# A two-layer Perceiver on one core: another chunk order and two DMA queues at the start, a four-slot ring in the second scan, and the second layer's mask added by VectorE

## The diff under test

- The 128-row chunk of the context comes first, not last. It and the first three matrices are loaded from ScalarE's DMA queue, the rest from SyncE's; the constants are loaded in two parts. TensorE runs ten 512-column bf16 products of zeros at the start, and ScalarE runs a small exponential at the start. GpSimd fills the ones of the value array ahead of its first power.
- Layer 1's scan uses four slots instead of three. Its values are projected in 7 groups of up to eight tiles instead of 13 of up to four, each group in a slot of the same ring.
- In layer 1's pass B TensorE adds no mask. VectorE adds a transposed bf16 mask to the scores in PSUM and writes them to SBUF, from where ScalarE takes the exponential. The tiles of a pair lie interleaved by head within a bank, in both layers.
- VectorE converts the mask, and a second transposed copy of it, in layer 0's pass B; GpSimd converts nothing. Layer 0's open-latent product is issued inside pass B.

```diff
...
-CHUNKS = [(a, min(a + W, S)) for a in range(0, S, W)]
+CHUNKS = [(0, T)] + [(a, a + W) for a in range(T, S, W)]
...
 K1_BANKS = (6, 4, 3, 6, 4, 6, 6, 2, 3, 6, 6, 4, 6)
-CTX_PIECES = [(0, W), (W, 3 * W), (3 * W, 7 * W), (7 * W, S)]
+CTX_PIECES = [(0, T), (T, T + 2 * W), (T + 2 * W, T + 6 * W), (T + 6 * W, S)]
 MH = S // 2
 NA = 2 * (2 * (NC - 1) + 1)
+FIRST_CONS = D + HG
+NWARM = 10
+V8 = [(t, min(t + 2 * VT, NT)) for t in range(0, NT, 2 * VT)]
...
+A1_PLACE, V1_PLACE = [], []
+_at = 0
+for _n in range(NA):
+    A1_PLACE.append(_at)
+    _at += 1
+    if _n % 6 == 3 and len(V1_PLACE) < len(V8):
+        V1_PLACE.append(_at)
+        _at += 1
+assert len(V1_PLACE) == len(V8)
...
-CONS, NCON = columns((("ident", D), ("fold", L), ("head", NH), ("hmask", HG), ("sel", 3 * 2 * (HD + 1)), ("lat", 2 * L),
+CONS, NCON = columns((("ident", D), ("hmask", HG), ("fold", L), ("head", NH), ("sel", 3 * 2 * (HD + 1)), ("lat", 2 * L),
                       ("cos2", HD), ("nsin", HD // 2), ("sin", HD // 2), ("iota", E1),
...
+        mask_t = sb("mask_t", [128, NT * L], BF16)
+        open_scores = b1[:, :, :].rearrange("p a n -> p (a n)").rearrange("p (b n) -> p b n", b=2)
...
+        def scan_bank(l, n):
+            return 2 * (A1_PLACE[n] % 4) if l else slot_bank(n)
...
             sp.dma_start(x[:, :], x_in).then_inc(x_in_sem, 16)
-            sp.dma_start(cons[:, :], cons_in).then_inc(cons_in_sem, 16)
-            sp.dma_start(mats[:, 0:3 * D], mats_in[:, 0:3 * D]).then_inc(first_mats_sem, 16)
+            sp.dma_start(cons[:, 0:FIRST_CONS], cons_in[:, 0:FIRST_CONS]).then_inc(first_cons_sem, 16)
             for n, (a, b) in enumerate(CTX_PIECES):
-                sp.dma_start(ctx_all[:, a:b], ctx_t[:, a:b]).then_inc(ctx_in[n], 16)
+                if n >= 1:
+                    sp.dma_start(ctx_all[:, a:b], ctx_t[:, a:b]).then_inc(ctx_in[n], 16)
+                if n == 1:
+                    sp.dma_start(cons[:, FIRST_CONS:], cons_in[:, FIRST_CONS:]).then_inc(cons_in_sem, 16)
             sp.dma_start(mats[:, 3 * D:], mats_in[:, 3 * D:]).then_inc(mats_sem, 16)
...
-            sp.wait_ge(mask_ready, 4)
+            sp.wait_ge(mask_ready, 3)
+            sp.dma_start(mask_raw[:, 0, :], mask_cols).then_inc(raw_in[0], 16)
+            sp.wait_ge(mask_ready, 5)
             sp.dma_start(w12, f0w12).then_inc(w0_sem, 16)
...
-            sp.wait_ge(v_ps, 2 * NC)
+            sp.wait_ge(v_ps, NC + len(V8))
...
             nc.gpsimd.memset(neg_half[:, :], -0.5).then_inc(pool_const, 1)
+            nc.gpsimd.memset(vall[:, :].rearrange("p (n d) -> p n d", d=HD + 1)[:, :, HD:HD + 1], 1.0).then_inc(v_ones_ready, 1)
             pool.wait_ge(pool_const, 1)
             power(0)
-            nc.gpsimd.memset(vall[:, :].rearrange("p (n d) -> p n d", d=HD + 1)[:, :, HD:HD + 1], 1.0).then_inc(v_ones_ready, 1)
-            for n in range(4):
-                half, part = n // 2, n % 2
-                pool.wait_ge(raw_in[n % 2], 16 * NRG * (n // 2 + 1))
-                nc.gpsimd.tensor_scalar(mask_add[:, half, part * MH:(part + 1) * MH], mask_raw[:, n % 2, :],
-                                        0.0, MASKED, ALU.is_equal, ALU.mult).then_inc(mask_ready, 1)
             for n in range(1, 6):
...
+            def take_v8(g):
+                a, b = V8[g]
+                bank = 2 * (V1_PLACE[g] % 4)
+                act.wait_ge(v_ps, NC + g + 1)
+                nc.scalar.activation(
+                    vall[:, a * NV:b * NV].rearrange("p (n d) -> p n d", d=HD + 1)[:, :, 0:HD],
+                    PS[:, bank:bank + 2, :].rearrange("p b n -> p (b n)")[:, 0:(b - a) * D].rearrange("p (n d) -> p n d", d=HD),
+                    ACT.Copy).then_inc(v_ready, 1)
             def exps(l):
                 for n in range(NB):
-                    act.wait_ge(s_ps, NB * l + n + 1)
+                    b = slot_bank(n)
+                    w = W if n // 2 < NT // 2 else W // 2
+                    if l:
+                        act.wait_ge(masked_ready, n + 1)
+                        src = open_scores[:, n % 2, 0:2 * w].rearrange("p (b n) -> p b n", b=2)
+                    else:
+                        act.wait_ge(s_ps, n + 1)
+                        src = PS[:, b:b + 2, 0:w]
                     if n >= PRING:
                         act.wait_ge(pv_done, NB * l + n - PRING + 1)
-                    b = slot_bank(n)
-                    w = W if n // 2 < NT // 2 else W // 2
-                    nc.scalar.activation(probs[:, n % PRING, :].rearrange("p (b n) -> p b n", b=2)[:, :, 0:w], PS[:, b:b + 2, 0:w],
+                    nc.scalar.activation(probs[:, n % PRING, 0:2 * W].rearrange("p (b n) -> p b n", b=2)[:, :, 0:w], src,
                                          ACT.Exp, scale=SCALE).then_inc(p_ready, 1)
...
-            act.wait_ge(cons_in_sem, 16)
+            act.dma_start(mats[:, 0:3 * D], mats_in[:, 0:3 * D]).then_inc(first_mats_sem, 16)
+            a, b = CTX_PIECES[0]
+            act.dma_start(ctx_all[:, a:b], ctx_t[:, a:b]).then_inc(ctx_in[0], 16)
+            act.wait_ge(zeros_ready, 1)
+            nc.scalar.activation(table_probe[:, :], zeros_b[:, 0:1], ACT.Exp).then_inc(table_ready, 1)
             take_k(0, 0)
-            pass_a(0)
+            pass_a()
...
-            pass_a(1)
+            for g in range(len(V8)):
+                take_v8(g)
...
-                    c, p = f // 2, f % 2
-                    b = slot_bank(n)
+                    c, p = (f + 1) // 2, (f + 1) % 2
+                    b = scan_bank(l, n)
                     dve.wait_ge(a_ps, NA * l + n + 1)
-                    if c < NC - 1:
+                    if c > 0:
...
+            def mask_scores():
+                for n in range(NB):
+                    tiles = min(2, NT - 2 * (n // 2))
+                    b = slot_bank(n)
+                    dve.wait_ge(s_ps, NB + n + 1)
+                    if n >= 2:
+                        dve.wait_ge(p_ready, NB + n - 1)
+                    w = HG * L * tiles
+                    nc.vector.tensor_tensor(
+                        out=open_scores[:, n % 2, 0:2 * w].rearrange("p (r a x) -> p r a x", r=2, a=HG),
+                        in0=PS[:, b:b + 2, 0:w].rearrange("p r (a x) -> p r a x", a=HG),
+                        in1=mask_t[:, None, None, 2 * L * (n // 2):2 * L * (n // 2) + L * tiles].to_broadcast([128, 2, HG, L * tiles]),
+                        op=ALU.add).then_inc(masked_ready, 1)
+            def convert_masks():
+                for n in range(4):
+                    half, part = n // 2, n % 2
+                    dve.wait_ge(raw_in[n % 2], 16 * NRG * (n // 2 + 1))
+                    nc.vector.tensor_scalar(mask_add[:, half, part * MH:(part + 1) * MH], mask_raw[:, n % 2, :],
+                                            0.0, MASKED, ALU.is_equal, ALU.mult).then_inc(mask_ready, 1)
+                dve.wait_ge(raw_in[0], 16 * (2 * NRG + 1))
+                nc.vector.tensor_scalar(mask_t[:, :], mask_raw[:, 0, :], 0.0, MASKED, ALU.is_equal, ALU.mult).then_inc(mask_ready, 1)
...
+            nc.vector.memset(zeros_b[:, :], 0.0).then_inc(zeros_ready, 1)
             dve.wait_ge(x_in_sem, 16)
             layernorm(0)
+            dve.wait_ge(first_cons_sem, 16)
+            queries(0)
             dve.wait_ge(cons_in_sem, 16)
-            queries(0)
             later_constants()
             maxima(0)
             shift_parts(0)
+            convert_masks()
             open_latents()
             finish(0)
             add_projected(0)
...
             queries(1)
             maxima(1)
             shift_parts(1)
+            mask_scores()
...
+            def ring_free(place):
+                scores = sum(1 for q in A1_PLACE if q <= place - 4)
+                values = sum(1 for q in V1_PLACE if q <= place - 4)
+                if scores > 0:
+                    pe.wait_ge(a_used, NA + scores)
+                if values > 0:
+                    pe.wait_ge(v_ready, NC + values)
...
+            def project_v8(g):
+                bank = 2 * (V1_PLACE[g] % 4)
+                ring_free(V1_PLACE[g])
+                for t in range(*V8[g]):
+                    k = t - V8[g][0]
+                    ins = nc.tensor.matmul(PS[:, bank + k // VT, k % VT * D:(k % VT + 1) * D], ctx_all[:, t * T:(t + 1) * T], mat["wv1"],
+                                           start=True, stop=True)
+                ins.then_inc(v_ps, 1)
...
             def fill_a(l, c, p):
                 a, b = CHUNKS[c]
-                f = 2 * c + p
-                banks = [slot_bank(2 * f + j // 2) + j % 2 for j in range(NRG)]
+                f = max(2 * c - 1, 0) + p
+                banks = [scan_bank(l, 2 * f + j // 2) + j % 2 for j in range(NRG)]
                 heads = [p] if b - a == W else [0, 1]
                 n = b - a
-                if f >= 1:
-                    pe.wait_ge(a_used, NA * l + 2 * f - 1)
+                if l:
+                    ring_free(A1_PLACE[2 * f + 1])
+                elif f >= 1:
```

(103 more changed lines are left out.)

## The computation

```python
# x (64,128), ctx (6272,128), mask (64,6272) int32; norm = layer norm
q = norm(x) @ wq0 ; k, v = ctx @ wk0, ctx @ wv0        # 16 heads of 8
x = x + softmax(q k^T * 8**-0.5) v @ wo0 + bo0         # layer 0: no mask
x = x + rope_self_attention(norm(x))
x = x + top1_of_8_experts(norm(x))
q = norm(x) @ wq1 + bq1 ; k, v = ctx @ wk1 + bk1, ctx @ wv1 + bv1
x = x + softmax(masked(q k^T * 8**-0.5, mask)) v @ wo1 + bo1
x = x + self_attention(norm(x)) @ wout1 + bout1
x = x + top2_of_16_plus_2_shared_experts(norm(x))
```

## Where the time went without the edit

| | |
|---|---|
| median of the runs | 369.7 us |
| the profiled execution, its own time | 370.45 us |
| its span | 368.7 us |
| mean granted TensorE clock | 0.954 |
| busy: PE, DVE, ACT, POOL | 303.1, 176.5, 136.1, 48.0 us |

### One profiled run, no edit

One profiled execution on the slowest core, in us unless ns is written; L12 is line 12 of the kernel. 1 busy time (PEld: TensorE's weight loads), 2 busy tenths in 40 slices (PEclk: granted clock), 3 DMA queues, 4 the chain that ended last, 5 costly groups with the idle time before them and its releaser, 6 DMA issues.

```text
span 368.7 us, 9080 instructions
## 1 busy us (share of the span) xinstructions
PE 303.1 (82%) x4193; PEld 170.3 (46%) x4195; DVE 176.5 (48%) x267; ACT 136.1 (37%) x173; POOL 48.0 (13%) x16
## 2 busy tenths in 40 slices
PE   2889889859999998899766767757999999957796
PEld 1333343436666664336333423335666666623233
DVE  3699999997000003633688878880000000043544
ACT  0222222228888882232101101115576677500220
POOL 2009999600000000000000000000000000000000
PEclk9999999969999999989999999999999999965599
DMA  7995762290000000000000000029600000000000
GB/s 222 411 215 115 159 141 51 60 396 2 4 4 2 4 2 2 0 0 2 2 0 2 0 0 3 0 66 438 272 4 4 2 4 4 2 0 2 0 0 5
DMA packets 2551, 23.95 MB, mean 65 GB/s; under 512 B 465, under 2 KB 721, under 8 KB 1234
## 3 DMA queue, kind: packets, MB, share of 16 engines
q1 hardware_dynamic: 2514, 23.37, 19.8%
HBM read 23.34 MB, written 0.03 MB: 63 GB/s over the span
## 4 chain that ended last, share of the span: by engine, by line
PE 54%; DVE 22%; ACT 14%; issue 8%; DMA 1%; POOL 0%; SPq 0%; POOLq 0%; DVEq 0%; ACTq 0%
DVE row_max L410 16%; PE PS L709 13%; ACT probs L312 13%; PE PS L764 12%; PE PS L752 5%; PE PS L703 4%; PE PS L759 3%; PE PS L677 3%; PE PS L957 2%; PE PS L780 1%; PE PS L976 1%; DMA region<-ctx_t 1%; PE PS L911 1%; PE PS L890 1%; PE PS L967 1%
## 5 line engine op out<-in xcount | busy, mean ns | idle before, releaser
L410 DVE TENSOR_REDUCE row_max<-PS 128x2 f32<-128x1024 f32 x96 | 113.2, 1221 | 18.9 <-PE PS L709 17.8
L312 ACT ACTIVATE probs<-PS 128x1024 f32<-128x1024 f32 (+1 forms) x100 | 95.1, 1004 | 42.7 <-PE PS L764 42.6
L709 PE MATMUL PS<-kall,qa 32*128 32x512 f32 (+1 forms) x416 | 54.8, 600 | 9.0 <-DVE row_max L410 7.2
L780 PE MATMUL PS<-probs,vall 128*9 128x64 f32 (+1 forms) x1568 | 53.9, 277 | 0.0
L764 PE MATMUL PS<-qa,kall 32*128 32x256 f32 x784 | 52.9, 385 | 0.0
L780 PEld LDWEIGHTS PS<-probs,vall 128*9 128x9 f32 (+1 forms) x1568 | 36.0, 99 | 25.5 <-issue 9.1
L295 ACT ACTIVATE vall<-PS 128x512 f32<-128x512 f32 (+1 forms) x26 | 14.9, 573 | 86.9 <-PE PS L686 86.9
L276 POOL TENSOR_SCALAR mask_add<-region 128x3136 bf16<-128x3136 int32 x4 | 43.0, 10773 | 22.1 <-DMA region<-mask_in 22.1
L764 PEld LDWEIGHTS PS<-qa,kall 32*128 32x128 f32 x784 | 37.8, 191 | 2.8
L266 POOL TENSOR_TENSOR rstd<-var_eps,neg_half 64x1 f32<-64x1 f32 x6 | 3.3, 546 | 272.3 <-DVE var_eps L367 272.3
L444 DVE COPY o_sb<-PS 128x256 f32<-128x256 f32 x4 | 1.5, 418 | 71.6 <-PE PS L780 71.6
(11 more groups left out here) (159 smaller groups left out, 191.6 us busy)
## 6 DMA issues: line engine op xcount, KB each, us to landing
region<-mask_in SPq DMA_DIRECT2D x16, 392.0 KB, 12.2
region<-f1w SPq DMA_DIRECT2D x1, 4608.0 KB, 14.6
region<-f0w SPq DMA_DIRECT2D x1, 4096.0 KB, 13.4
region<-f1w SPq DMA_DIRECT2D x1, 2304.0 KB, 20.1
region<-ctx_t SPq DMA_DIRECT2D x1, 1344.0 KB, 10.8
region<-ctx_t SPq DMA_DIRECT2D x1, 1024.0 KB, 8.0
b<-b_in SPq DMA_DIRECT2D x1, 1024.0 KB, 14.6
mats<-mats_in SPq DMA_DIRECT2D x1, 780.0 KB
```

What stands on the lines that cost most here:

```text
L312: nc.scalar.activation(probs[:, n % PRING, :].rearrange("p (b n) -> p b n", b=2)[:, :, 0:w], PS[:, b:b + 2, 0:w], ACT.Exp, scale=SCALE).th ...
L410: nc.vector.tensor_reduce(out=row_max[:, p, 2 * s:2 * s + 2, c], in_=PS[:, b:b + 2, :], axis=AX.X, op=ALU.max).then_inc(a_used, 1)
L709: ins = nc.tensor.matmul(PS[:, banks[j], i * n:(i + 1) * n], qa[rg(j), h * 2 * L:(h + 1) * 2 * L], kall[rg(j), a:b], start=not l, stop=Tru ...
L780: ins = nc.tensor.matmul(PS[RG * g:RG * g + m, 6, W // 2 * s + ha * L:W // 2 * s + hb * L], vall[:, t * NV + (HG * j + ha) * (HD + 1):t * ...
```

## Forecast, written ahead of the run

No engine is full for long; short cycles between two engines set each stage. 369.7 less 4 (start), 6 (second scan) and 1 (second pass B) gave 358.7 us; predicted 358.5, between 352 and 364.

## Timing with the edit

The kernel now needs 2.5% less time.

| | before | after |
|---|---|---|
| median of the runs (us) | 370.21 | 362.3 |
| lowest to highest | 369.64 to 373.97 | 359.54 to 362.37 |
| ratio, with its 95% interval | | 0.9746 (0.9701 to 0.9791) |
| span of the profiled execution | 368.7 | 360.5 |
| mean granted TensorE clock | 0.954 | 0.938 |

By the ratio the kernel became 2.5% faster. To see where, the span is cut at five marks of VectorE that both kernels have: the end of each scan (its first small reduction, `negm`), the end of each pass B (the first copy to `o_sb`) and layer 1's queries (`qa`). All times in us; the rightmost column is the difference.

What follows compares the result with a forecast made beforehand.

Steps and rivals of the forecast that it cites:

- the start: Start and layer 0's scan: steady rhythm about 3 us sooner, narrow chunk's 1.21 us at the end gone; 4 us off.
- the second pass B: Layer 1's pass B: mask addition on VectorE, loop of 2.7 to 2.8 us a pair instead of 2.82; 1 us off.
- the second scan: Layer 1's scan: four slots hide the fill, three fills and a value group take about 7.8 us, not 8.5; saves about 6.
- the rest stays: All stages outside the start, first scan, second scan and second pass B: no change in time.
- The mask's place: Mask conversion on VectorE, where that engine is idle for some 49 of 61 us: costs nothing.
- The rival: Second pass B: scores, addition and exponential in turn, 3.6 us a pair, about 380 us; slower was given 0.03.

## Afterwards

### Why the prediction was right in its number, and where its steps missed

**The main cause of the gain is the four-slot ring in layer 1's scan, with its values in seven groups.** The kernel before with that part alone measured 362.23 us, a ratio of 0.9743 (0.964 to 0.9845), and the whole change 0.9746 (0.9701 to 0.9791). The whole change without it measured 0.998 (0.9927 to 1.0033). In the traces the scan goes from 70.87 to 61.60 us with the ring and stands at 70.65 without. The forecast of 358.5 us, with a range of 352 to 364, was a sum of 4 us from the start, 6 from this scan and 1 from the second pass B; measured were 362.3 us against 370.21, so 7.9 us less where 11 were forecast. The time lies in the range; the terms did not come out. In the profiled executions they were 0.4, 9.3 and 0.1 us. That the total still held is in part luck: the start gave 3.6 us less than forecast and the second scan 3.3 us more. Layer 0's pass B, which was to stay, took 1.8 us longer. The fourth slot and the larger value groups came in together, and no run divides the gain between them; at the end of the scan, where no value group comes between, the reductions run without a pause (from 227.41 us to the end of the scan at 238.86).

**The second scan: right mechanism, mis-sized term.** The prediction said that on three slots a fill waits for one reduction (2.83 us a fill), that four slots hide this, and that a group of eight value tiles then sets the step, with about 7.8 us for three fills. The trace has 7.32: 1.51 us from a fill to its first reduction (181.98 to 183.49), 2.41 us of reductions until the third fill can start (185.90), 1.40 us for that fill, then 2.00 us for the values, up to the next fill at 189.30. The group was counted as two times 1.16 us, that is 2.32, while eight tiles in a row keep TensorE for 2.00 us until the next fill begins. Over seven groups that is 7 times 0.32, or 2.2 us, of the 3.3 us that the forecast lacked. The rest lies in the other parts of the 7.8 us, which the prediction does not list, and in its rounding to about 6.

**The start: the term left out TensorE's speed.** The prediction took off 4 us: the steady rhythm 3 us sooner, because of fewer keys in the first chunk, a free ScalarE table and a freer GpSimd, plus 1.21 us at the end. It did not ask at which clock the first products would run. In the profile of the changed kernel, the key projection at 9.12 us still takes 2.08 us, and slow products run back to back until 14.46; the rhythm is 0.8 us later than before. Yet in four of the five other kernels with this start the same product takes 1.12 or 1.13 us from about 8 us on, and layer 0's scan ends at 70.60 to 71.41 us instead of 74.76, which is about the 4 us that were forecast. In the fifth, the one with products of zeros ahead of pass B, it takes 2.08 us at 8.25, at a granted clock of 0.50 from 8 to 10 us, and the scan ends at 73.29 us. So with ten products of zeros at the start TensorE was early at full speed in some executions and not in others; what decides it stays open. No run leaves the zeros out of this start, so what they bring is not shown. The granted clock reads 1.00 from 8 to 14 us in the trace of the changed kernel, so there only the duration of a known product shows the speed.

**But time won there did not last.** The kernel with all parts but the ring reached the end of layer 0's scan 3.93 us sooner than the one before (70.83 against 74.76) and layer 1's queries only 0.12 us sooner (176.39 against 176.51). Its pass B of layer 0 took 67.45 us instead of 64.82, with 2.1 us of new gaps of TensorE and a granted clock at or near 0.50 from 70 to 80 us; the rest of the layer took 1.18 us more, with a further fall of the clock at 142 to 145 us. The prediction said that the rest stays.

**The mask's place was not free.** The prediction said that the conversion lies where VectorE is idle and costs nothing. For VectorE that is so: five conversions of 1.79 us lie in a pass in which it idles most of the time. But the mask's loads moved into the same pass, and TensorE gained two gaps there, of 1.73 and 1.39 us, released by no engine, the first beside the loads and the second just behind them. With loads and conversions back in the scan the gaps were gone; no conversion runs in either gap. The Trainium skill, in "Runtime: NRT & Kernel Launch", section "Instruction fetch mechanics", says that each sequencer fetches its instructions through its own DMA queue, and that this is mostly hidden. The page of this profile lists such a queue beside the bulk loads (33 packets and 0.54 MB before, 30 and 0.49 MB after); that it starved is an explanation which fits, not one that a run shows.

**The second pass B: the rhythm was right, the clock was left out.** The loop of two additions, the second exponential, its value products and the next scores was put at 2.7 to 2.8 us a pair; measured are 5.37 us for two, 2.69 for one, against 2.82. Putting the mask back on TensorE made the pass 2.1 us longer (75.65 against 73.53). What took this away again is the granted clock: TensorE idles 4.32 us ahead of the pass, instead of 2.24, and runs its first pairs at 1.2 GHz. Two parts of the change lengthen that wait, and either alone was enough to lose the clock: the ring, with which TensorE fills its slots early (3.87 us with the ring alone), and the narrow chunk in first place (3.30 us with everything but the ring). With products of zeros in that wait the clock stayed at 1.00 and the pass took 70.86 us, 2.67 less. The ring on its own made this pass 2.0 us longer than before (75.65 against 73.66). The Trainium skill, in "TensorE: Matmul & The Clock Gate", section "What's actually happening", says that the array's clock halves after idling and returns with work; the traces of layer 1 agree: 2.24 us of idleness before this pass kept it, 3.30, 3.87 and 4.32 lost it, one trace each. In layer 0 the length of the wait did not decide alone: after the same 2.35 us of idleness the kernel before ran its first pairs at 0.50, and the one with the ring alone at 1.00.

**The rival** was a pass in which products, addition and exponential run in turn, 3.6 us a pair and about 380 us in all. It did not happen, with 2.69 us a pair: the additions of one pair run beside the value products of another.

### What to carry to other kernels

Follow the loop of waits by hand with each buffer count: one more slot, with fewer and larger value groups, turned "latency of a fill plus one reduction" into six reductions in a row and gave 9.3 us, while a faster start, a mask moved off TensorE and two DMA queues together gave nothing that could be measured. When a deeper ring lets TensorE finish early, look at what it does until the next stage: an idle stretch there can cost the next stage its clock, and products of zeros into a free slot, 2.67 us here, can be worth as much as a lighter inner loop, 2.1 us here. When loads are moved to a stretch where one engine is idle, look also for gaps without a releaser on the busy one. Before a term goes into a sum, check at which clock its products would run.

### What was not expected of the hardware

- An eight-column bf16 cast on VectorE took 10.10 us beside a 10.77 us int32 conversion of GpSimd, instead of 0.19 us, while 128x1024 reductions out of PSUM kept their 1.22 us beside the same kind of conversion. The Trainium skill, in "SBUF — State Buffer", section "Who interferes with whom", says that a cast can take the port pair that VectorE shares with GpSimd and that a reduction never contends; both agree with these rows.
- Converting 128x3136 int32 values to bf16 took 1.79 us on VectorE and 10.77 us on GpSimd.
- Identical code can meet another clock: the kernel before had a granted clock of 0.50 around 80 us, after TensorE had idled 2.35 us, and its pass B took 64.82 us; the same code with only layer 1's scan changed showed no such fall after the same 2.35 us, and its pass took 62.33 us.
